# Prologue order, routing 0's picks and weight split, one expert tile, and the order of attention 1 in a four-stage kernel

## The chip, the cores and the metric

The kernel runs on one core of a Trainium2 chip. A core has five engines, each with its own queue of instructions that it executes in order: PE (matrix multiplication), DVE (vector), ACT (scalar functions), POOL (GpSimd) and SP (here only issuing transfers). Engines wait for each other through semaphores. The metric is device microseconds of one execution, the median of several runs.

## The reference, cut to what matters

Two layers work on 4096 tokens of width 256 (64 sequences of 64). Each layer adds a gated cross attention and a gated mixture of experts.

```python
x = x + tanh(g_xattn[0]) * L0_xattn(layernorm(x), ctx, ...)      # 16 query heads, 4 kv heads of 128, RMS norm, rope
x = x + tanh(g_ffn[0])   * L0_ffn(layernorm(x), ...)             # 8 experts, top 2, 256 -> 512 -> 256
x = x + tanh(g_xattn[1]) * L1_xattn(layernorm(x), ctx, mask, ..) # 16 heads of 16, scores clipped, layernorm of the result
x = x + tanh(g_ffn[1])   * L1_ffn(layernorm(x), ...)             # 12 experts, top 2, capacity ceil(4096 / 12 * 1.25)

def L0_ffn(x):                                                    # what routing 0 and experts 0 compute
    top_w, top_i = top_k(x @ gate, 2); top_w = softmax(top_w)
    return sum over the two of top_w * (silu(x @ w0[e]) * (x @ w1[e])) @ wo[e]
```

## The kernel before, in words

The 4096 tokens are 32 tiles of 128 rows. Five stages follow one another, each a block in which every engine has its own program: `attention0`, `route0`, `experts0`, `attention1`, `experts1`. All weights are split into a high and a low fp16 half, so that a product is three fp16 matmuls (high by high, low by high, high by low). The tokens' residual stays in SBUF as `X`.

**Attention 0.** `RopeTables` makes the sines and cosines in parts: DVE `reduce` (lines 95 to 101), ACT `sines` (111 to 114), SP `store` (119), after which SP loads them tile by tile as `raw`. `WeightSplit` loads pieces of 128x1024 into a ring of slots, ACT makes the high half (`high_only`, L161), DVE the low half (`low_scaled`, L167). There are 6 pieces for wk, wq, wv and 4 for wo before the loop. A tile passes through statistics (DVE L732), xn (L740), x's turn on PE, its high and low halves, the projections k, q, v (PE L521), the rotations (DVE L765, L766), a chain of adds, roots and scales on POOL, turns on PE, scores, and the output. Tile 0 runs alone, then tile 1, then a loop over the rest.

**Routing 0.** From the logits DVE finds the two best experts of each token (`hot`), PE counts ranks and totals, and DVE computes the row `rowf` of each (token, choice) in a list sorted by expert, in 64 columns of 128. To invert it into `index`, 16 picks run: for four columns each, DVE makes `here` (place in the tile) and `token` (tile number, times the token), and PE adds their products into `table`. In between, 24 weight pieces are split: ACT makes the high half, PE computes the remainder into `rest` (4 fp32 and 2 fp16 matmuls), ACT casts it to the low half (L1200).

**Experts 0.** 72 tiles of 128 sorted rows (`J`, made even): POOL gathers the rows (L1315, one indirect transfer a tile), PE turns them (L1341) and multiplies (L1357), SP stores.

**Attention 1.** A software pipeline over 32 tiles written by hand: in pass n an engine works on tile n - l for the lags l = 0 to 6, in the order of its `iteration`. POOL gathers the experts' result rows (L1628), DVE adds them into X (L1819), makes x's statistics and xn, PE projects, DVE caps the scores (L1847, two a tile), ACT takes exponentials, PE weighs, DVE normalizes, and so on to `a_yn` (L1894), its turn on PE and the logits of the next router. SP loads one tile's context per pass (`load_context`, L1589).

## Time and profile before

| what | us |
|---|---|
| median of 3 runs | 1848.91 (1848.89 to 1850.81) |
| the profiled execution | 1847.28 |
| its span, first to last instruction | 1845.5 |
| PE busy / DVE / ACT / POOL | 1687.8 / 1264.2 / 1071.2 / 886.4 |
| attention 0 (to 1001.70) | 1001.7 |
| routing 0 | 75.4 |
| experts 0 | 342.2 |
| attention 1 | 312.0 |
| experts 1 | 114.2 |

Times are counted from the span's first instruction. The stage borders are where one block's last engine ends. "Busy" is the time in which an engine executes; what stands in square brackets behind a row is the idle time of that engine just before it and what ended it.

### The profile page before, as it was taken

The numbers are of one execution on the slowest core, as the hardware profiler recorded it, in microseconds if no ns is written. First come the engines' busy times: TensorE is split into PE (matmuls) and PEld (weight loads), VectorE is DVE, ScalarE is ACT, GpSimd is POOL, SyncE is SP. The second block draws the span as 40 slices with busy tenths as digits, with TensorE's granted clock in tenths as the row PEclk, the third lists the DMA queues.
The fourth block names the chain that finished last, engine by engine and source line by source line (L and its number), as shares of the span: only waits on it lengthen the run. The fifth ranks groups of instructions, "written<-read, shape, count | busy, mean of one in ns | idle before, by whom it ended". The sixth has DMA issues, their size and how long they took to land. (4 is left out here: it accounts for less than half of the span.)

```text
span 1845.5 us, 46691 instructions
## 1 busy us (share of the span) xinstructions
PE 1687.8 (91%) x13766; PEld 1247.8 (68%) x13766; DVE 1264.2 (69%) x2623; ACT 1071.2 (58%) x3154; POOL 886.4 (48%) x1239
## 2 busy tenths in 40 slices
PE   2189999999999999999996989999996899999799
PEld 1167777777777777777774546666664777777477
DVE  5677877877878778778775634444444688888666
ACT  3377777767777777777675633333332556565343
POOL 2167767767777677677670022222221456555000
PEclk9689999999999999999998989999998899999799
DMA  5110101101101101011012621111111111111001
GB/s 174 46 49 26 37 26 30 37 18 37 35 21 37 30 26 37 22 33 37 19 53 88 189 70 60 59 58 58 61 58 43 45 43 43 45 46 40 1 32 61
DMA packets 108739, 89.02 MB, mean 48 GB/s; under 512 B 48129, under 2 KB 99074, under 8 KB 108674
## 3 DMA queue, kind: packets, MB, share of 16 engines
q1 hardware_dynamic: 102146, 70.27, 12.9%
q0 software_dynamic: 6528, 17.83, 3.4%
q8 instruction: 47, 0.77, 0.2%
q14 instruction: 18, 0.15, 0.0%
HBM read 61.84 MB, written 26.21 MB: 48 GB/s over the span
## 5 line engine op out<-in xcount | busy, mean ns | idle before, releaser
L962 ACT ACTIVATE score<-score,nb,rqT 128x128 f32<-128x128 f32 x512 | 224.4, 448 | 1.3 <-DVE nb L788 1.3
L1315 POOL DMA_INDIRECT e_rows<-y,index x72 | 68.2, 947 | 322.2 <-PE e_turn_x L1341 241.8
L434 POOL TENSOR_TENSOR q<-q 128x512 f32<-128x512 f32 x128 | 159.3, 1278 | 19.8 <-DVE q L766 19.8
L805 DVE TENSOR_TENSOR attnT_lo<-outp,attnT_hi 128x512 f16<-128x512 f32 x128 | 87.7, 685 | 104.7 <-ACT attnT_hi L976 104.7
L1417 ACT ACTIVATE e_iThi<-e_turn_i 128x512 f16<-128x512 f32 x72 | 43.0, 597 | 173.2 <-PE e_turn_i L1349 173.2
L636 PE MATMUL outp<-wo_hi,attnT_hi 128*128 128x256 f16 x512 | 139.9, 273 | 1.4 <-DVE attnT_lo L805 1.4
L636 PE MATMUL outp<-wo_lo,attnT_hi 128*128 128x256 f16 x512 | 139.6, 273 | 0.0
L636 PE MATMUL outp<-wo_hi,attnT_lo 128*128 128x256 f16 x512 | 139.6, 273 | 0.0
L626 PE MATMUL outp<-PT,v 128*128 128x256 f32 x512 | 131.9, 380 | 3.8 <-DVE attnT_lo L805 3.8
L603 PE MATMUL score<-kT,qT 128*128 128x128 f32 x1024 | 135.2, 275 | 0.0
L603 PEld LDWEIGHTS score<-kT,qT 128*128 128x128 f32 x1024 | 126.9, 192 | 1.7
L927 ACT ACTIVATE proj<-proj 128x128 f32<-128x128 f32 x256 | 69.1, 270 | 78.3 <-DVE k L766 72.6
L962 ACT ACTIVATION_READ_ACCUMULATOR score<-score,nb,rqT 128x1 f32 x512 | 114.3, 223 | 0.0
L1357 PE MATMUL e_up<-e_w_hi,e_xThi 128*128 x288 | 110.1, 382 | 1.1 <-DVE e_xTlo L1436 1.1
L1357 PE MATMUL e_up<-e_w_lo,e_xThi 128*128 x288 | 110.2, 383 | 0.0
L1357 PE MATMUL e_up<-e_w_hi,e_xTlo 128*128 x288 | 110.2, 383 | 0.0
L460 POOL TENSOR_TENSOR rq<-rq,half_neg 128x8 f32<-128x8 f32 x64 | 105.1, 1642 | 5.0
L434 POOL TENSOR_TENSOR k<-k 128x512 f32<-128x512 f32 x64 | 84.5, 1320 | 44.8 <-DVE k L766 44.8
L626 PEld LDWEIGHTS outp<-PT,v 128*128 128x128 f32 x512 | 89.8, 191 | 15.3 <-ACT PT L970 2.9
L521 PE MATMUL proj<-wq_hi,kv_hi 128*128 128x512 f16 x256 | 96.9, 378 | 0.7 <-ACT sq L933 0.6
L521 PE MATMUL proj<-wq_hi,kv_lo 128*128 128x512 f16 x256 | 97.0, 379 | 0.0
L521 PE MATMUL proj<-wq_lo,kv_hi 128*128 128x512 f16 x256 | 97.0, 379 | 0.0
(327 smaller groups left out, 5302.4 us busy)
## 6 DMA issues: line engine op xcount, KB each, us to landing
sorted<-e_result SPq DMA_DIRECT2D x72, 128.0 KB, 1.7
split_b_stage<-in_e_w SPq DMA_DIRECT2D x16, 512.0 KB, 4.4
raw<-rope_tables SPq DMA_DIRECT2D x192, 32.0 KB, 2.0
xt<-in_x SPq DMA_DIRECT2D x32, 128.0 KB, 2.3
ctx<-in_ctxT SPq DMA_DIRECT2D x32, 128.0 KB, 2.2
rope_tables<-table SPq DMA_DIRECT2D x4, 1024.0 KB, 4.4
xres<-in_x SPq DMA_DIRECT2D x32, 128.0 KB, 2.1
y<-yn SPq DMA_DIRECT2D x32, 128.0 KB, 1.7
```

The source lines that it names most:

```text
L434: pool.tensor_tensor(y, y, z, ALU.add).then_inc(po_add, 1)
L460: pool.tensor_tensor(rq[:, part], rq[:, part], half_neg[:, part], ALU.pow).then_inc(po_r, 1)
L521: i = pe.matmul(out, left(c, a), right(c, b), start=(n == 0), stop=(n == len(steps) - 1))
L603: i = pe.matmul(score[w % 2][:, m * P:(m + 1) * P], qT[:, b, h:h + 2, :], kT[:, b, h // GROUP, :], start=True, stop=True)
L626: i = pe.matmul(outp[:, k * 256:(k + 1) * 256], v[:, b, g * HD0:(g + 1) * HD0], PT[:, w % 2, 2 * k:2 * k + 2, :], start=True, stop=True)
L636: i = pe.matmul(outp[:, 0:D], attnT[a][:, h, :, :], wo[b][:, h * D:(h + 1) * D], start=(h == 0 and a == b), stop=(h == H0 - 1 and a == 1))
L805: dve.tensor_tensor(attnT[1][:, part, w // 2, :], outp[:, :].rearrange("p (h s) -> p h s", h=2 * GROUP), attnT[0][:, part, w // 2, :], ALU ...
L927: i = act.activation(y, y, ACT.Square, accum_out=ssk[:, n * KV0 + h:n * KV0 + h + 1])
L962: i = act.activation(part, part, ACT.Exp, bias=nb[:, w % 2, m:m + 1], scale=rqT[:, w // 2, pair:pair + 1], accum_out=es[:, w % 2, m:m + 1])
L1315: pool.indirect_dma_start(rows[:, t % SLOTS, :], None, y1, bass.IndirectOffsetOnAxis(ap=index[:, t:t + 1], axis=0)).then_inc(rows_in[t % S ...
L1357: i = pe.matmul(bank[:, 0:width], left[a][:, k, c * P:(c + 1) * P], right[b][:, bass.ds(e * (chunks * width) + c * width, width)], start=( ...
L1417: act.activation(iT[0][:, 1 - k, :], turn_i[1 - k][:, :], ACT.Copy).then_inc(ac_i, 1)
```

## The change

1. **Prologue of attention 0.** The first part of the rope tables covers 2 tiles (4 of 64 columns) instead of 8 tiles; the other parts are 16, 16, 16 and 12 columns. SP loads wk's piece first, then tile 0's x and context, then the constants, then the five other pieces. Iteration 0 is written out on each engine, with the weight splits, the second rope part and wo's first high halves between its steps. The staging ring has 6 slots, and the late weights are loaded at once.
2. **Routing 0.** A pick is 8 short DVE instructions with per-partition scalars instead of 3 broadcast ones; the loop is unrolled, with 3 buffers. The weight of the choice, `dest`, `behind` and `expert` move behind the picks. Of the 24 pieces every third (8) is split by POOL: it scales the staged piece in place and subtracts the high half. PE has 16 remainders left, placed anew. At the end POOL issues the first four gathers of experts 0.
3. **Experts 0** runs 71 tiles.
4. **Attention 1.** `LAGS` is 10, the order of each engine is new and finer, `yn` moves from DVE to ACT (with a shift that POOL computes), and a context is loaded one pass earlier.

```diff
-    TILES = 8
+    FIRST, TILES = 2, 8
...
-        self.parts = [slice(k, min(2 * NT, k + n)) for k in range(0, 2 * NT, n)]
+        edges = [0, *range(2 * self.FIRST, 2 * NT, n), 2 * NT]
+        self.parts = [slice(*part) for part in zip(edges, edges[1:])]
...
-            split.load(sp, 0, FIRST)
+            split.load(sp, 0, K)
...
             rope.prepare(dve)
             rope.reduce(dve, 0)
-            split.low_scaled(dve, 0, QKV)
-            iteration(0, None, None)
+            split.low_scaled(dve, 0, K)
+            statistics(0)
+            standard_x(0)
+            split.low_scaled(dve, K, 2)
+            low_x(0)
+            split.low_scaled(dve, 2, 3)
+            rope.reduce(dve, 1)
+            split.low_scaled(dve, 3, QKV)
+            rotate(0, "k0")
...
+            split.high_only(act, 0, K)
             rope.sines(act, 0)
+            high_context(0)
+            split.high_only(act, K, 2)
+            high_x(0)
             split.high_only(act, 2, QKV)
-            iteration(0, None, None)
-            split.high_only(act, QKV, ALL)
-            for k in range(1, len(rope.parts)):
+            rope.sines(act, 1)
...
+            split.high_only(act, QKV, ALL - 2)
...
+    @staticmethod
+    def by_pool(n):
+        return n % 3 == 2
+
+    @staticmethod
+    def turn(n):
+
+        return n // 3 if n % 3 == 2 else n // 3 * 2 + n % 3
```

```diff
+            for r in range(R):
+                if r >= DEEP:
+                    dve.wait_ge(pe_pick, r - DEEP + 1)
+                for q in range(4):
+                    b = r * 4 + q
+                    dve.tensor_scalar(here[:, r % DEEP, q, :], consts["count"][:, 0:P], place_of[:, b:b + 1], None,
+                                      ALU.is_equal)
+                    i = dve.tensor_scalar(token[:, r % DEEP, q, :], consts["count"][:, 0:J], tile_of[:, b:b + 1],
+                                          consts["token"][:, b:b + 1], ALU.is_equal, ALU.mult)
+                i.then_inc(dv_pick, 1)
...
+            chain(dve.tensor_tensor(behind[:, :, :], end[:, :].unsqueeze(1).broadcast_to([P, J, E0]),
+                                    consts["count"][:, 0:J].unsqueeze(2).broadcast_to([P, J, E0]), ALU.is_le))
+            dve.wait_ge(pe_pick, R)
+            dve.tensor_copy(index[:, :], table[:, 0:J]).then_inc(dv_hot, 1)
...
+            chain(dve.tensor_copy(dest[:, :, :].rearrange("p k t -> p (k t)"), rowf[:, :]))
...
+            dve.wait_ge(ac_const, EXP)
...
+        @block.gpsimd
+        def _(pool):
+            for n in range(2, N, 3):
+                j, slot = split.turn(n), split.slot(n)
+
+                pool.wait_ge(split.high_made, n + 1)
+                pool.tensor_scalar(slot, slot, WSCALE, None, ALU.mult).then_inc(po_part, 1)
+                pool.wait_ge(po_part, 2 * j + 1)
+                pool.tensor_tensor(split.pieces[n][2], slot, split.pieces[n][1], ALU.subtract).then_inc(po_part, 1)
+            pool.wait_ge(dv_hot, INDEX)
+            for k in range(len(rows_in)):
+                pool.indirect_dma_start(rows[:, k, :], None, y1, bass.IndirectOffsetOnAxis(ap=index[:, k:k + 1], axis=0)
+                                        ).then_inc(rows_in[k], 16)
...
+            M = len(turned)
+            FIRST = 5
+            remainder(0)
+            pe.wait_ge(dv_hot, HOT)
             pe.matmul(rank[:, :], consts["before"][:, :], hot16[:, :], start=True, stop=True).then_inc(pe_count, 1)
...
+            for i in range(1, FIRST):
+                remainder(i)
+            i = FIRST
             for r in range(R):
                 pick(r)
-                if FIRST + r < N:
-                    remainder(FIRST + r)
...
+                if r % 3 == 2 and i < M:
+                    remainder(i)
+                    i += 1
+            for i in range(i, M):
+                remainder(i)
```

```diff
+            step(J - 2, J // 2 - 1, 1, True, True, True)
+            step(J - 1, J // 2, 0, True, True, False)
+            step(J, J // 2, 1, False, True, False)
...
-    LAGS = 6
+    LAGS = 10
...
-                    sp.wait_ge(e_v, last(1, t - 1, 1))
-                    sp.sem_inc(s_turn, 1)
+                    sp.wait_ge(e_v, last(1, t - 2, 1))
+                    sp.sem_inc(step, 1)
...
             def root_y(t):
                 pool.wait_ge(v_sty, last(2, t, 2))
-                power(2, p_ry, t, 2)
+                if not (isinstance(t, int) and t == 0):
+                    pool.wait_ge(a_sy, last(1, t - 1, 1))
+                power(2, p_ry, t, 3)
+                move(2, p_ry, t)
...
 
+            def standard_y(t):
+                act.wait_ge(p_ry, last(3, t, 3))
+                if not (isinstance(t, int) and t == 0):
+                    act.wait_ge(e_y, last(1, t - 1, 1))
+                act.activation(yn[:, :], row(t), ACT.Identity, bias=shift[:, 2:3], scale=rstd[:, 2:3]).then_inc(a_sy, 1)
...
             def iteration(g, odd):
+                if g[8] is not None:
+                    high_y(g[8])
                 if g[5] is not None:
-                    high_y(g[5])
+                    turned_context(g[5])
+                if g[4] is not None:
+                    exponentials(g[4], 0)
                 if g[3] is not None:
-                    exponentials(g[3], 1)
+                    keep_query(g[3])
+                if g[4] is not None:
+                    exponentials(g[4], 1)
+                if g[3] is not None:
+                    keep_key(g[3])
+                if g[7] is not None:
+                    standard_y(g[7])
                 if g[2] is not None:
-                    keep_query(g[2])
-                    keep_key(g[2])
-                if g[1] is not None:
-                    high_x(g[1])
+                    high_x(g[2])
                 if g[3] is not None:
-                    turned_context(g[3])
-                if g[2] is not None:
-                    keep_value(g[2])
-                    exponentials(g[2], 0)
...
-    sorted0 = scratch("sorted0", J * P)
+    sorted0 = scratch("sorted0", (J - 1) * P)
```

On DVE, at the program's start: what stood ahead of tile 0's first steps before (`turns` and `angle` are the rope part, `wk_lo`, `wq_lo`, `wv_lo` the low halves, `stats` to `xn` tile 0).

```order
L95 TENSOR_TENSOR angle<-pos_f,freq 128x1024
L97 TENSOR_SCALAR turns<-angle 128x1024
L98 TENSOR_SCALAR turns<-turns 128x1024
L100 SCALAR_TENSOR_TENSOR angle<-turns,angle 128x1024 x3
L101 TENSOR_SCALAR angle<-angle 128x1024
L167 SCALAR_TENSOR_TENSOR wk_lo<-split_a_stage,wk_hi 128x1024
L167 SCALAR_TENSOR_TENSOR wq_lo<-split_a_stage,wq_hi 128x1024 x4
L167 SCALAR_TENSOR_TENSOR wv_lo<-split_a_stage,wv_hi 128x1024
L730 ISA
L732 BN_STATS stats<-xt 128x6
L734 BN_AGGR mv<-stats 128x2
L740 TENSOR_SCALAR xn<-xt,mv,rstd 128x256
```

And what stands there now, from the end of the first rope part to the start of the second:

```order
L99 TENSOR_SCALAR turns<-turns 128x256
L101 SCALAR_TENSOR_TENSOR angle<-turns,angle 128x256 x3
L102 TENSOR_SCALAR angle<-angle 128x256
L169 SCALAR_TENSOR_TENSOR wk_lo<-split_a_stage,wk_hi 128x1024
L768 ISA
L770 BN_STATS stats<-xt 128x6
L772 BN_AGGR mv<-stats 128x2
L778 TENSOR_SCALAR xn<-xt,mv,rstd 128x256
L169 SCALAR_TENSOR_TENSOR wq_lo<-split_a_stage,wq_hi 128x1024
L783 TENSOR_TENSOR kv_lo<-turnA,kv_hi 128x2x128
L169 SCALAR_TENSOR_TENSOR wq_lo<-split_a_stage,wq_hi 128x1024
L96 TENSOR_TENSOR angle<-pos_f,freq 128x1024
```

Tile 0's steps stand behind the first of six low halves now, and the first rope part has 256 elements a row instead of 1024; a part of 1024 follows behind the third low half.

On PE, at the start of routing 0 (`r_rest` is a piece's remainder, `r_rank` and `r_total` the counts), before:

```order
L1228 MATMUL r_rest<-split_b_stage,r_scaled 128x512 x2
L1231 MATMUL r_rest<-e_w_hi,r_minus 128x512 x2
L1228 MATMUL r_rest<-split_b_stage,r_scaled 128x512 x2
L1231 MATMUL r_rest<-e_w_hi,r_minus 128x512 x2
L1247 MATMUL r_rank<-r_hot,before 128x512
L1248 MATMUL r_total<-r_hot,ones 128x512
```

In the changed kernel the place reads:

```order
L1333 MATMUL r_rest<-split_b_stage,r_scaled 128x512 x2
L1336 MATMUL r_rest<-e_w_hi,r_minus 128x512 x2
L1351 MATMUL r_rank<-r_hot,before 128x512
L1352 MATMUL r_total<-r_hot,ones 128x512
L1333 MATMUL r_rest<-split_b_stage,r_scaled 128x512 x2
L1336 MATMUL r_rest<-e_w_hi,r_minus 128x512 x2
L1333 MATMUL r_rest<-split_b_stage,r_scaled 128x512 x2
```

The counts stand behind one remainder now, where two stood. On DVE, between the sorted row `r_rowf` and the picks (`r_here`, `r_token`), before:

```order
L1158 CAST dest<-r_rowf 128x64
L1160 TENSOR_TENSOR r_behind<-r_end,count 128x576
L1162 TENSOR_REDUCE r_expf<-r_behind 128x72
L1163 TENSOR_SCALAR r_expf<-r_expf 128x72
L1164 CAST expert<-r_expf 128x72
L1166 TENSOR_SCALAR r_tile_of<-r_rowf 128x64
L1167 TENSOR_SCALAR r_tile_of<-r_tile_of 128x64
L1168 SCALAR_TENSOR_TENSOR r_place_of<-r_tile_of,r_rowf 128x64
L1173 UNCONDITIONAL_BRANCH
L1173 ISA
L1179 ISA
L1179 TENSOR_TENSOR r_here<-count,r_place_of 128x512
```

In the changed kernel, from `r_rowf` on:

```order
L1248 TENSOR_REDUCE r_rowf<-r_row 128x64
L1250 TENSOR_SCALAR r_tile_of<-r_rowf 128x64
L1251 TENSOR_SCALAR r_tile_of<-r_tile_of 128x64
L1252 SCALAR_TENSOR_TENSOR r_place_of<-r_tile_of,r_rowf 128x64
L1260 TENSOR_SCALAR r_here<-count,r_place_of 128x128
L1262 TENSOR_SCALAR r_token<-count,r_tile_of,token 128x72
```

`dest`, `r_behind`, `r_expf` and `expert` have left this place, the loop's branch is gone, and a pick begins with short instructions.

On ACT, in attention 1: one pass behind the loop before (`yThi` is y's high half, `a_E` exponentials, `a_qT` and `a_kz` query and key, `a_xThi` x's high half, `a_cxT` the result's turn, `a_vz` the values):

```order
L2014 ACTIVATE yThi<-a_turn 128x2x128
L1964 ACTIVATE a_E<-a_E 128x512
L1971 ACTIVATE a_qT<-a_proj,a_bq 128x128 x2
L1981 ACTIVATE a_kz<-a_proj,a_key_bias,a_key_scale 128x2x64 x4
L2000 ACTIVATE a_xThi<-a_turn 128x256
L2008 ACTIVATE a_cxT<-a_fin,a_bv 128x128 x2
L1992 ACTIVATE a_vz<-a_proj 64x16x16 x2
L1964 ACTIVATE a_E<-a_E 128x512
```

In the changed kernel a pass reads:

```order
L2143 ACTIVATE yThi<-a_turn 128x2x128
L2137 ACTIVATE a_cxT<-a_fin,a_bv 128x128 x2
L2093 ACTIVATE a_E<-a_E 128x512
L2100 ACTIVATE a_qT<-a_proj,a_bq 128x128 x2
L2093 ACTIVATE a_E<-a_E 128x512
L2110 ACTIVATE a_kz<-a_proj,a_key_bias,a_key_scale 128x2x64 x4
L2088 ACTIVATE a_yn<-X,a_shift,a_rstd 128x256
L2129 ACTIVATE a_xThi<-a_turn 128x256
L2121 ACTIVATE a_vz<-a_proj 64x16x16 x2
```

`a_yn` stands in ACT's pass now, `a_cxT` has moved ahead of the exponentials, and the two exponentials stand on either side of the query.

## Rows read from the trace of the kernel before

**Rows 1.** Busy time by stretch: length, PE, PEld, DVE, ACT, POOL, clock, DMA share, GB/s.
```profile
122.20:941.30 819.10, 819.10 (x5801) 623.53 (x5800) 638.63 (x1249) 606.32 (x2088) 589.18 (x783) 1.00 0.12 32
1001.70:1077.10 75.40, 69.17 (x274) 38.16 (x274) 39.40 (x92) 48.10 (x51) 0.00 (x0) 0.94 0.54 167
1419.30:1731.30 312.00, 266.61 (x4160) 223.77 (x4160) 236.29 (x650) 168.87 (x450) 167.25 (x294) 0.94 0.14 41
```

**Rows 2.** Timeline of DVE at the start: start, duration, instruction, idle before and releaser.
```profile
3.40 1.23 DVE L95 TENSOR_TENSOR angle<-pos_f,freq 128x1024 f32<-128x1024 f32 x1
...
28.75 1.22 DVE L167 SCALAR_TENSOR_TENSOR wv_lo<-split_a_stage,wv_hi 128x1024 f16<-128x1024 f32 x1 [9.20 <-ACT wv_hi L161]
29.89 0.42 DVE L732 BATCH_NORM_STATS2 stats<-xt 128x6 f32<-128x256 f32 x1
```

**Rows 3.** Timeline of DVE and POOL from the first rotation to wo's low halves.
```profile
37.50 0.69 DVE L765 TENSOR_TENSOR k<-proj,tab 128x512 f32<-128x512 f32 x1 [3.63 <-PE proj L521]
...
53.14 1.64 POOL L460 TENSOR_TENSOR rq<-rq,half_neg 128x8 f32<-128x8 f32 x1
...
57.44 4.63 DVE L167 SCALAR_TENSOR_TENSOR wo_lo<-split_a_stage,wo_hi 128x1024 f16<-128x1024 f32 x4 [8.82 <-ACT wo_hi L161]
```

**Rows 4.** Timeline of DVE at the fourth rope part and the second tile's start.
```profile
82.57 1.23 DVE L95 TENSOR_TENSOR angle<-pos_f,freq 128x1024 f32<-128x1024 f32 x1 [3.11 <-ACT table L114]
...
94.71 0.43 DVE L732 BATCH_NORM_STATS2 stats<-xt 128x6 f32<-128x256 f32 x1 [4.96 <-ACT tgate L1046]
```

**Rows 5.** Groups by line in routing 0, ACT: count, busy us, mean ns, idle before.
```profile
L161 ACT ACTIVATE e_w_hi<-split_b_stage 128x1024 f16<-128x1024 f32 x16 | 16.8, 1049 | 3.5 <-DMA split_b_stage<-in_e_w 3.5
...
L1200 ACT ACTIVATE e_w_lo<-r_rest 128x1024 f16<-128x1024 f32 x16 | 16.4, 1024 | 14.0 <-PE r_rest L1231 14.0
```

**Rows 6.** Timeline of DVE and PE in routing 0.
```profile
1013.67 0.18 DVE L1132 TENSOR_SCALAR r_m<-r_diff 128x32 f32<-128x32 f32 x1 [6.35 <-ACT r_diff L1208]
...
1021.28 0.19 DVE L1158 CAST dest<-r_rowf 128x64 int32<-128x64 f32 x1
...
1023.55 0.19 DVE L1166 TENSOR_SCALAR r_tile_of<-r_rowf 128x64 f32<-128x64 f32 x1
...
1030.03 1.01 PE L1238 MATMUL r_table<-r_token,r_here 128*128 128x72 f32 x8
1030.87 1.93 PE L1228 MATMUL r_rest<-split_b_stage,r_scaled 128*128 128x512 f32 x4
1033.07 1.01 PE L1238 MATMUL r_table<-r_token,r_here 128*128 128x72 f32 x8
```

**Rows 7.** Timeline of PE, the first turn of experts 0.
```profile
1081.33 0.69 PE L1341 MATMUL e_turn_x<-ident,e_rows 128*128 128x128 f32 x2 [5.51 <-DMA e_rows<-y,index]
```

**Rows 8.** Groups of POOL by line: count, busy us, mean ns, idle before.
```profile
L434 POOL TENSOR_TENSOR q<-q 128x512 f32<-128x512 f32 x128 | 159.3, 1278 | 19.8 <-DVE q L766 19.8
L1315 POOL DMA_INDIRECT e_rows<-y,index x72 | 68.2, 947 | 322.2 <-PE e_turn_x L1341 241.8 <-POOLq L1089 79.2 <-issue 1.2
```

**Rows 9.** Busy time of one expert tile, and of 30 tiles of attention 1.
```profile
1382.99:1387.54 4.55, 4.55 (x31) 3.04 (x30) 2.30 (x5) 1.47 (x3) 0.94 (x1) 1.00 0.22 53
1446.18:1710.71 264.53, 241.72 (x3893) 204.03 (x3893) 215.28 (x591) 156.33 (x419) 149.74 (x261) 1.00 0.15 43
```

**Rows 10.** Waits in attention 1: total us, times, longest.
```profile
PE a_proj L1680 <- DMA a_cT<-context_parts: 14.6, 26, 0.6
```

**Rows 11.** Timeline of DVE and POOL in attention 1, three places.
```profile
1430.29 0.73 POOL L1655 TENSOR_TENSOR X<-X,a_beta 128x256 f32<-128x256 f32 x1
1430.86 0.48 DVE L1819 SCALAR_TENSOR_TENSOR X<-a_rows,a_share,X 128x256 f32<-128x256 f32 x1 [0.96 <-DMA a_rows<-sorted,a_now]
...
1456.47 0.41 DVE L1894 TENSOR_SCALAR a_yn<-X,a_mv,a_rstd 128x256 f32<-128x256 f32 x1
...
1580.04 0.72 POOL L1655 TENSOR_TENSOR X<-X,a_beta 128x256 f32 x1
1580.09 0.82 DVE L1894 TENSOR_SCALAR a_yn<-X,a_mv,a_rstd 128x256 f32 x1
```

More of the change, by code:

```diff
@@ L369, in _ @@
             load(1)
-            for k in range(1, len(rope.parts)):
+            for k in range(2, len(rope.parts)):
                 rope.store(sp, k)
@@ L1197, in low @@
             def low(n):
-                act.wait_ge(pe_rest, n + 1)
-                act.activation(split.pieces[n][2], rest[n % 2][:, :], ACT.Copy).then_inc(split.low_made, 1)
-            for n in range(len(split.pieces)):
+                i = split.turn(n)
+                act.wait_ge(pe_rest, i + 1)
+                act.activation(split.pieces[n][2], rest[i % 2][:, :], ACT.Copy).then_inc(split.low_made, 1)
+            for n in range(N):
                 split.high_only(act, n, n + 1)
-                if n >= 1:
+                if n >= 1 and not split.by_pool(n - 1):
```

383 lines of the change are left out of this document (217 added, 166 removed).

## The prediction

> **What bounds the kernel now.** I read the stages first (busy time per stretch), because a change in four places must be judged in each place by itself. In the rest of attention 0 PE is busy for all of 819.10 us [rows 1]; nothing that only loads weights earlier can pay there, so the all-at-once loading of the later pieces is costed at nothing: SP issues them, under a PE that is full. In routing 0 PE is busy 69.17 of 75.40 us, in attention 1 266.61 of 312.00 [rows 1]. The first 94.7 us are a chain of short work on one tile; there I read the timeline. It shows DVE making the first quarter of the rope angles at 3.40 and splitting weights until 28.75 + 1.22, and only then the first statistics at 29.89 [rows 2] and the first rotation at 37.50 [rows 3]. Later DVE stands idle 8.82 us until wo is there (57.44), then runs the three other parts of the angles, from about 62 (57.44 + 4.63) to the second tile's start at 94.71, from where the loop is steady [rows 3, 4].
>
> **The change, part by part.** Times are those of the profiled execution (1847.28 us, span 1845.5), which lies 1.6 below the median shown, 1848.91; I add my sum to the median.
>
> *Prologue.* The first part falls to 4 of 64 columns, the statistics and x's split move ahead of four fifths of the weight splits, and 16 columns move into the shadow before the first rotation. What leaves DVE's way ahead of the projections: three quarters of the first angle part, 5.4 of 7.2 (a cycle of parts is 10.3, half of 62 to 82.57, of which DVE idles 3.11 [rows 3, 4]); a 16-column part, 7.2, comes in before the rotations. The projections no longer wait for all six low pieces but for one. Counting DVE's new list one after the other (4-column part 1.8, statistics, xn and x's low half together 1.5, set by the 0.42 of the statistics, six pieces at 1.22 = 7.3 [rows 2], 16-column part 7.2, start 3.4, and about 7 of loads and hand-offs that the list meets) gives the first rotation at about 28.5 for 37.50: -9. Behind it the POOL chain is unchanged in length (I allow +1, since the tables now sit beside DVE's splits), and wo's high halves are issued partly before the chain ends, so wo's low halves end about 3.7 after it where they now end 7.3 after (57.44 + 4.63 = 62.07 against 53.14 + 1.64 = 54.78 [rows 3]): -3.6. Three parts of 16 columns were left (one every 10.3); now 16, 16 and 12 are left: the last is a quarter shorter on DVE and ACT, -2.1. Sum -13.5. Bounds: -17 if the hand-offs cost nothing, -8 if the loads of x and the context, which stand behind more of SP's issues, come no earlier than half of the way.
>
> *Routing 0.* Now PE does 24 remainders and 16 picks back to back: a pick 0.84, a piece 2.20 (1030.03, 1030.87, 1033.07 [rows 6]). After, 16 remainders stay and ACT's lows (1.02) fall by 8 of 24, its highs (1.05) don't [rows 5]. Rank and total stand right behind the first remainder, the chain on DVE no longer waits 6.35 us for the exponential (1013.67 [rows 6]), and 2.3 us of it (1021.28 to 1023.55, dest to expert) go behind the picks: picks start on PE at about 1020.9, when five remainders are done, instead of about 1027 (3.04 before 1030.03). Then 16 picks and 5 remainders, 14 + 11 = 25: 1045.9. Then ACT is what is last: nine highs and seven lows, 9 x 1.05 + 7 x 1.02 = 16.6 [rows 5] from the remainder before the last pick: 1061.5, with the last high at 1060.5. Behind that high POOL has its last piece, then four gathers, then experts start. No row shows POOL on 1024 columns. Its add of 512 takes 1.28 [rows 8], so a subtraction of 1024 at most 2.56, I take 2.35; its scaling reads one operand, between 1.0 and 2.6, I take 1.4: 3.75 a piece (bounds 3.4 to 5.1), and 8 pieces, 30 us, fit. Four gathers at 0.95 [rows 8], with an issue each, I set at 5 us. So the first turn would come at 1069.6, against 1081.33 [rows 7]: -11.7.
>
> That holds only if DVE and POOL don't hinder each other. Rows on this: DVE's TENSOR_SCALAR of 128x256 with two pointer operands, the form of the new picks, takes 0.41 alone (1456.47) and 0.82 beside a POOL add of 0.72 that began 0.05 before it (1580.09, 1580.04) [rows 11]: it waited nearly the whole POOL instruction. A SCALAR_TENSOR_TENSOR with two operands in SBUF at 1430.86 kept its 0.48 beside POOL's add of 0.73 at 1430.29 [rows 11]. So each of the 128 short picks can stand behind a POOL instruction of 1.4 or 2.35 us. While the picks run (28 us) POOL does about four pieces, 15 us; DVE needs 16 picks x 4 x (0.22 + 0.21 - 0.07), about 23 us, between ends of 17 and 28 (the nearest rows: 0.17 to 0.41). Blocked for most of those 15 us, the picks take 8.7 to 14 us longer, and all behind them too: -3 to +3. I choose -3, since the picks' form is that of the blocked row.
>
> The Trainium skill, in "SBUF — State Buffer", section "Who interferes with whom", says that tensor_scalar can hold the port pair shared with GpSimd and that whoever comes second is fully blocked; the trace agrees for TENSOR_SCALAR (0.82 for 0.41). The same section of the Trainium skill says that an instruction with two SBUF inputs also contends with a GpSimd instruction that reads SBUF; the row at 1430.86 doesn't show it. By that rule the routing would give nothing; with no contention at all it would give -11.7.
>
> *71 expert tiles.* A tile takes 4.55 us with PE full [rows 9], and one is dropped: -4.6. Stores and gathers shrink with it. Bounds: -4 to -5.
>
> *Attention 1.* A tile takes 264.53/30 = 8.82, of which PE is busy 241.72/30 = 8.06 [rows 9]. The rest is PE waiting; 14.6 us, 26 times, for the context's transfer [rows 10], which is issued only when value(t-1) is done and is now issued a whole pass earlier. DVE is busy 7.18 a tile and loses yn (0.4 alone, 0.82 blocked, [rows 11]); ACT gains it (0.42, on 5.2) and POOL a third small operation (about 0.3, on 5.0). With ten lags every hand-off has a pass in which to land. I take 8.1 a tile: -0.7 x 30 = -21. At both ends: the fill is deeper (+2.5, between 0 and +6), the drain after the last scores shorter by the finer order (-3, between -4 and +5); together about nothing. Bounds: -27 (8.05 and both ends good) and -8 (8.45, half of PE's waits remain, and 3 us lost at the ends).
>
> Sum: -13.5 - 3 - 4.6 - 21 = -42: 1848.9 - 42 = about **1807 us**.
>
> **Rivals.**
> - *The block doesn't bite in routing.* Half of the picks' time on POOL may fall where DVE waits for PE anyway. Then the whole -11.7: 1798. For it: the picks now have three buffers. Chance 0.22.
> - *Attention 1 gets half.* PE's waits then move from the context to another hand-off, e.g. keep_query or the block of DVE's caps (0.7 each) behind POOL's add_beta, as yn is now. 8.45 a tile: -11 for -21, about 1818. Chance 0.17.
> - *Attention 1 gets nothing.* Each engine walks its list in order, and a list that fits 8.8 as before would give 1829. Chance 0.06.
> - *A ring in attention 1, slower than before.* yn on ACT waits for POOL's root, POOL's next root waits for ACT's yn, and ACT's high half waits for PE's turn of yn, ahead of the exponentials that PE's weighing needs. If this loop of four engines, and not PE's sum, sets the tile, its price is (tile - 8.82) x 30; the other parts give 21, so it decides from 9.5 us a tile on; at 10, 1863. Against it: the loop has ten passes to close in, and its members are under 1 us each. Chance 0.03.
> - *Rule rival: POOL and DVE block each other also with two-input operations.* Then the prologue's tables and DVE's splits (two inputs each) stand one behind another, and so do POOL's pieces and the chain: prologue -10, routing +3: about 1817 in all. Against it the 0.48 at 1430.86 [rows 11]. Chance 0.07. It is the Trainium skill's rule on two SBUF inputs, named above.
>
> **How the numbers follow.** Forecast 0.45, the others as given. The forecast's own terms make 1800 to 1816. To hold eight in ten the range takes in the unblocked routing at its best (prologue -17 with it: 1792) and attention 1 with half or less (1828): **1792 to 1828**. Faster by over 0.2% (3.7 us, about what a measurement of this kernel can tell from no change): every case but the ring and a mishap in two parts at once, 0.95; within 0.2%: 0.02; slower: 0.03.
>
> **What would show it.** Prologue: first rotation near 28.5 and the first statistics of the second tile near 81. Routing: first DVE pick near 1018 less what the prologue saved; DVE's 128-column picks at 0.22 or at 1 to 2 us where they lie beside a POOL instruction; POOL's pieces at 1.4 and 2.35; the first turn of experts 79.6 us after the stage's start now (1081.33 less 1001.70), 76.6 after by the forecast and 68 to 83 by the bounds. Experts: 71 tiles of 4.55. Attention 1: caps 8.1 apart, PE's wait for the context gone. The prediction is wrong if the caps stand 8.6 or more apart, or if POOL's pieces take more than 5 us, for then POOL and not ACT ends the routing (8 pieces, 40 us, with the last only behind the last high).

## The result: faster, by less than half of the forecast

The changed kernel takes 1830.46 us (median of four runs, 1828.56 to 1832.38), the kernel before 1848.90 in the same runs: a ratio of 0.990 (0.9883 to 0.9917), 18.4 us less, where 42 were forecast with 1828 as the upper end. The sign was right, the size wasn't. In the two profiled executions the span falls from 1845.50 to 1827.87, and these 17.6 us can be put down stage by stage. Each border below is the start of one instruction on the timeline: DVE's first rotation, the first statistics of the second tile, PE's first remainder, the first turn of experts 0; then the end of the last expert result, the start of the second score tile's cap on DVE, the start of the last one's, and the end of DVE's last work on the logits.

| stage (us) | before | after | difference | forecast |
|---|---|---|---|---|
| start to first rotation | 37.50 | 31.50 | -6.00 | -9 |
| first rotation to second tile | 57.21 | 54.57 | -2.64 | -4.7 |
| second tile to first remainder (attention 0) | 910.83 | 913.22 | +2.39 | 0 |
| first remainder to first turn (routing 0) | 75.79 | 85.47 | **+9.68** | -3 |
| first turn to last result (experts) | 335.67 | 331.09 | -4.58 | -4.6 |
| to attention 1's second cap (fill) | 29.18 | 31.39 | +2.2 | +2.5 |
| 30 tiles of attention 1 | 264.53 | 242.93 | -21.60 | -21 |
| last cap to the end of attention 1 (drain) | 17.97 | 21.36 | +3.4 | -3 |
| what follows | 116.82 | 116.34 | -0.5 | 0 |

The experts came as forecast, and attention 1's tiles within 1 us; its two ends, taken as nothing together, cost 5.6 us, so that the stage gave 16.0 for 21. The prologue gave two thirds of its term (8.6 of 13.5) and lost some of it again; routing 0 lost where it was to gain. Of the 25 us between the forecast column and the measured one, 12.7 lie in the routing, 6.4 in the drain, 5.1 in the prologue and 2.4 in the rest of attention 0.

The busy time by stretch, with the columns of [rows 1], for the routing, two stretches in it, attention 1's steady part and its drain in the changed kernel:

```profile
999.29:1084.76 85.47, 60.48 (x226) 35.07 (x227) 51.33 (x164) 38.85 (x41) 43.44 (x20) 0.80 0.44 143
1021.37:1030.07 8.70, 8.70 (x29) 6.45 (x30) 8.41 (x40) 0.00 (x0) 0.00 (x0) 0.50 0.00 0
1043.86:1050.84 6.98, 6.85 (x21) 4.40 (x21) 6.72 (x32) 0.00 (x0) 0.00 (x0) 0.54 0.32 117
1447.24:1690.17 242.93, 242.93 (x3875) 206.20 (x3876) 189.26 (x548) 165.50 (x444) 155.87 (x287) 1.00 0.16 46
1690.17:1711.60 21.43, 13.69 (x88) 8.98 (x87) 9.66 (x29) 6.50 (x15) 5.10 (x14) 0.56 0.00 1
```

In the steady part PE is now busy in all of its 242.93 us, 8.10 a tile for 8.82 [rows 9]. In the routing PE's mean granted clock is 0.80 (0.94 in [rows 1]), and POOL, idle before, is busy 43.44 us.

The prologue, on the timelines of DVE, SP and POOL (start, duration, instruction, idle before it and what ended that); they answer to [rows 3, 4]:

```profile
31.50 0.69 DVE L803 TENSOR_TENSOR k<-proj,tab 128x512 f32<-128x512 f32 x1 [1.23 <-issue]
53.18 2.36 DVE L169 SCALAR_TENSOR_TENSOR wo_lo<-split_a_stage,wo_hi 128x1024 f16<-128x1024 f32 x2 [6.10 <-ACT wo_hi L163]
86.07 0.43 DVE L770 BATCH_NORM_STATS2 stats<-xt 128x6 f32<-128x256 f32 x1 [4.32 <-ACT tgate L1117]
```
```profile
10.88 0.66 SPq L120 DMA_DIRECT2D rope_tables<-table  x1
20.19 0.56 SPq L356 DMA_DIRECT2D raw<-rope_tables  x1
```
```profile
25.41 0.98 POOL L426 TENSOR_TENSOR tab<-raw,qw 128x128 f32<-128x128 f32 x1 [9.96 <-DMA raw<-rope_tables]
26.35 1.44 POOL L428 TENSOR_TENSOR tab<-raw,qw 128x128 f32<-128x128 f32 x1
...
30.54 0.45 POOL L426 TENSOR_TENSOR tab<-raw,kw 128x128 f32<-128x128 f32 x1
...
49.12 1.64 POOL L465 TENSOR_TENSOR rq<-rq,half_neg 128x8 f32<-128x8 f32 x1
```

The tables of the first rotation can't start before 25.41: POOL waited 9.96 us for the angles, which SP stored at 10.88 behind five weight pieces and read back at 20.19. From 26.35 on a table takes 1.44 us; the last two, where DVE no longer works beside POOL, take 0.45. The row at 49.12 is the end of POOL's chain.

The routing on the timelines of POOL, DVE and PE, in the changed kernel; DVE's and PE's rows answer to [rows 6, 7]:

```profile
1008.67 2.13 POOL L1288 TENSOR_TENSOR e_w_lo<-split_b_stage,e_w_hi 128x1024 f16<-128x1024 f32 x1
1011.19 2.79 POOL L1286 TENSOR_SCALAR split_b_stage<-split_b_stage 128x1024 f32<-128x1024 f32 x1 [0.39 <-ACT e_w_hi L163]
1014.06 2.18 POOL L1288 TENSOR_TENSOR e_w_lo<-split_b_stage,e_w_hi 128x1024 f16<-128x1024 f32 x1
1016.21 2.85 POOL L1286 TENSOR_SCALAR split_b_stage<-split_b_stage 128x1024 f32<-128x1024 f32 x1
1019.14 2.12 POOL L1288 TENSOR_TENSOR e_w_lo<-split_b_stage,e_w_hi 128x1024 f16<-128x1024 f32 x1
...
1074.32 2.12 POOL L1288 TENSOR_TENSOR e_wo_lo<-split_b_stage,e_wo_hi 128x1024 f16<-128x1024 f32 x1
1076.62 1.22 POOL L1291 DMA_INDIRECT e_rows<-y,index  x1 [0.18 <-POOL e_wo_lo L1288]
...
1080.66 0.95 POOL L1291 DMA_INDIRECT e_rows<-y,index  x1 [0.31 <-issue]
```
```profile
1008.82 0.69 DVE L1243 TENSOR_TENSOR r_row<-r_row,r_rank 128x512 f32<-128x512 f32 x1
1009.54 1.80 DVE L1244 TENSOR_TENSOR r_row<-r_row,r_base 128x512 f32<-128x512 f32 x1
1011.38 1.41 DVE L1246 TENSOR_TENSOR r_row<-r_row,r_hot 128x512 f32<-128x512 f32 x1
...
1014.29 2.03 DVE L1252 SCALAR_TENSOR_TENSOR r_place_of<-r_tile_of,r_rowf 128x64 f32<-128x64 f32 x1
1016.35 0.97 DVE L1260 TENSOR_SCALAR r_here<-count,r_place_of 128x128 f32<-128x128 f32 x1
...
1019.10 2.22 DVE L1262 TENSOR_SCALAR r_token<-count,r_tile_of,token 128x72 f32<-128x72 f32 x1
1021.24 0.27 DVE L1260 TENSOR_SCALAR r_here<-count,r_place_of 128x128 f32<-128x128 f32 x1
1021.43 0.31 DVE L1262 TENSOR_SCALAR r_token<-count,r_tile_of,token 128x72 f32<-128x72 f32 x1
1021.66 0.27 DVE L1260 TENSOR_SCALAR r_here<-count,r_place_of 128x128 f32<-128x128 f32 x1
```
```profile
1021.37 5.40 PE L1343 MATMUL r_table<-r_token,r_here 128*128 128x72 f32 x24 [7.48 <-DVE r_token L1262]
1026.56 3.71 PE L1333 MATMUL r_rest<-split_b_stage,r_scaled 128*128 128x512 f32 x4
...
1030.82 2.79 PE L1343 MATMUL r_table<-r_token,r_here 128*128 128x72 f32 x24
1033.45 1.93 PE L1333 MATMUL r_rest<-split_b_stage,r_scaled 128*128 128x512 f32 x4
...
1084.76 0.66 PE L1449 MATMUL e_turn_x<-ident,e_rows 128*128 128x128 f32 x2 [13.51 <-DVEq L1540]
```

A piece on POOL takes 2.8 + 2.13 = 4.95 us, not 3.75. The three longest rows on DVE end 0.06 to 0.54 us behind one of POOL's subtractions: 1009.54 + 1.80 = 1011.34 behind 1008.67 + 2.13 = 1010.80, 1014.29 + 2.03 = 1016.32 behind 1014.06 + 2.18 = 1016.24, 1019.10 + 2.22 = 1021.32 behind 1019.14 + 2.12 = 1021.26. The add at 1008.82 lies wholly beside the first of these subtractions and takes its 0.69 all the same; of its two inputs one, `r_rank`, is in PSUM, the memory that matmuls write to. PE stands idle 7.48 us for the picks' columns, and then runs everything at twice its time: 24 matmuls in 5.40 where the same 24 take 2.79 at 1030.82, a remainder in 3.71 where the next takes 1.93. POOL's last piece ends at 1076.44, the fourth gather is issued by 1081.61, and the first turn comes only at 1084.76.

### The profile page after: what moved, and what is told of

It reads as the page before. It is cut to its first block and busy times, and to the rows that moved or that the text cites. A ratio compares the mean times of both kernels' runs of the same rounds, so it can differ in the third digit from the quotient of the medians.

```text
span 1827.9 us, 46576 instructions
## 1 busy us (share of the span) xinstructions
PE 1685.0 (92%) x13688; PEld 1248.7 (68%) x13688; DVE 1257.0 (69%) x2674; ACT 1073.6 (59%) x3178; POOL 938.6 (51%) x1286
## 5 line engine op out<-in xcount | busy, mean ns | idle before, releaser
L1421 POOL DMA_INDIRECT e_rows<-y,index x67 | 63.5, 947 | 242.9 <-PE e_turn_x L1449 242.9
L1736 POOL DMA_INDIRECT a_rows<-sorted,a_now x64 | 63.8, 997 | 73.6 <-DVE X L1930 63.0
```

The lines of the kernel that those rows point to most:

```text
L1421: pool.indirect_dma_start(rows[:, t % SLOTS, :], None, y1, bass.IndirectOffsetOnAxis(ap=index[:, t:t + 1], axis=0)).then_inc(rows_in[t % S ...
L1736: pool.indirect_dma_start(rows[:, k, :], None, sorted0, bass.IndirectOffsetOnAxis(ap=now[:, k:k + 1], axis=0)).then_inc(rows_in[k], 16)
```

## The experiments

Every kernel below computes the whole reference. The routing is the start of the first remainder to the first turn of experts 0, the tile is a thirtieth of the stretch between the second and the last cap; both as in the table above, from one profiled execution each. The ratio is to the kernel before, in the same set of runs on one chip; its medians there were 1849.88 (e1 to e4), 1848.64 (e5 to e8) and 1849.51 (e9 to e11).

| kernel | first rotation | second tile | first remainder | routing | tile | drain | time | ratio, 95% |
|---|---|---|---|---|---|---|---|---|
| before | 37.50 | 94.71 | 1005.54 | 75.79 | 8.82 | 17.97 | 1848.90 | 1 |
| changed | 31.50 | 86.07 | 999.29 | 85.47 | 8.10 | 21.36 | 1830.46 | 0.9883-0.9917 |
| e1 | 31.34 | 86.06 | 999.04 | 75.37 | 8.16 | 18.66 | 1819.10 | 0.9818-0.9852 |
| e2 | 30.59 | 85.62 | 999.27 | 81.90 | 8.09 | 18.14 | 1823.19 | 0.9842-0.9891 |
| e3 | 31.34 | 86.31 | 999.73 | 74.03 | 8.16 | 20.88 | 1818.47 | 0.9811-0.9844 |
| e4 | 31.41 | 85.94 | 999.08 | 68.03 | 8.10 | 18.57 | 1808.54 | 0.9754-0.9791 |
| e5 | 30.82 | 86.15 | 999.79 | 85.65 | 9.02 | 20.22 | 1857.66 | 1.0032-1.0070 |
| e6 | 31.09 | 87.47 | 1001.51 | 85.63 | 8.10 | 21.62 | 1831.78 | 0.9884-0.9922 |
| e7 | 29.53 | 84.91 | 998.46 | 68.87 | 8.10 | 21.40 | 1812.65 | 0.9770-0.9821 |
| e8 | 26.01 | 82.47 | 993.24 | 68.99 | 8.10 | 21.40 | 1805.54 | 0.9739-0.9792 |
| e9 | 37.88 | 95.08 | 1006.11 | 75.79 | 8.65 | 17.31 | 1842.28 | 0.9950-0.9978 |
| e10 | 31.18 | 87.21 | 1001.20 | 77.65 | 8.09 | 17.93 | 1821.61 | 0.9842-0.9872 |
| e11 | 25.22 | 83.12 | 994.39 | 67.90 | 8.10 | 22.14 | 1806.86 | 0.9750-0.9777 |

The theory for the routing: POOL's work and the order of the picks cost more than the shorter picks give, by the blocks on DVE, by PE's idle time with its lower clock, and by the gathers at the end. The rival: the short picks themselves, or the weights' loads, are what is slow, and POOL only shows it.

**e1: the routing of before in the changed kernel.**

```diff
-def route0(nc, NT, J, logits, consts, dest, weight, expert, index, weights, ident, y1, rows, rows_in):
+def route0(nc, NT, J, logits, consts, dest, weight, expert, index, weights, ident):
...
-        split = TurnedSplit(nc, ctx, "split_b", weights, 6)
...
+        split = WeightSplit(nc, ctx, "split_b", weights, 5)
...
-            for t in range(SLOTS, J):
-                pool.wait_ge(pe_x, done(t, SLOTS))
+            for t in range(J):
+                if t >= SLOTS:
+                    pool.wait_ge(pe_x, done(t, SLOTS))
```

> Routing 0 of the kernel before (broadcast picks, no piece on POOL, gathers in experts 0) inside the changed kernel; 71 tiles, the prologue and attention 1 stay changed. All theories: the first turn of experts 0 comes 75.8 us after the first remainder again, where the changed kernel needs 85.5, and the total falls by about 9.7 us to about 1821. If the total falls by much less, the lost time of routing 0 was covered elsewhere and routing isn't the cause of the miss.

Measured: 1819.10, a routing of 75.37. The 10.1 us less there come back in the total, which falls by 11.4; of what follows, the drain is 2.7 shorter and the 30 tiles are 1.8 longer. The new routing 0 is a loss of its own.

**e2: the four gathers back at the start of experts 0.**

```diff
-            pool.wait_ge(dv_hot, INDEX)
-            for k in range(len(rows_in)):
-                pool.indirect_dma_start(rows[:, k, :], None, y1, ...).then_inc(rows_in[k], 16)
             pool.wait_ge(po_part, 2 * (N // 3))
```

> The changed kernel with the first four gathers back in experts 0. Theory (POOL's drain at the block's end waits 6.9 us for the gathers' descriptors and holds the barrier): the first turn comes 81 to 82 us after the first remainder for 85.5, total -3.6 us, about 1827. Rival (the gathers' landing is what takes the time, where they stand doesn't matter): 0 to +1.3 us.

Measured: 81.90. The timelines of POOL and PE in e2:

```profile
1078.04 1.22 POOL L1418 DMA_INDIRECT e_rows<-y,index  x1 [1.31 <-POOLq L1180]
1081.17 0.69 PE L1446 MATMUL e_turn_x<-ident,e_rows 128*128 128x128 f32 x2 [9.62 <-DMA e_rows<-y,index]
```

The first gather starts 1.42 us later than in the changed kernel (1076.62), and the turn that needs it 3.6 us earlier, 3.1 us behind it and not 8.1. In the changed kernel the four gathers stand ahead of the end of the routing's block, and all engines wait there until POOL is through: its drain at the block's end shows in the trace's records from 1076.64 to 1083.55. A gather that is started early but must be finished before a common border is not early.

**e3: no piece on POOL; e4: four pieces on POOL, far apart; e10: eight as in the change, but one remainder behind each pick.** All three have e2's gathers.

```diff
     def by_pool(n):
-        return n % 3 == 2
+        return n in ()                   # e3; e4: (9, 14, 18, 22); e10: n % 3 == 2
...
-            FIRST = 5
+            FIRST = 8                    # e4: 7; e10: 5
...
-                if r % 3 == 2 and i < M:
+                if i < M:
```

> The changed kernel with short picks, but no piece on POOL: all 24 remainders on PE, eight ahead of the picks and one behind each pick, gathers in experts 0. Theory (POOL's long instructions block DVE's short ones): DVE's adds and scalars in the chain return to 0.69 and 0.2, every 128-column pick takes 0.27, PE is full, first turn 73 to 76 us after the first remainder, total about 1819 to 1821. Rival (the short picks themselves are too slow, 1.7 us of DVE each): gaps on PE ahead of picks, first turn 80 or more, total 1825 or more.

> Four pieces on POOL (9, 14, 18, 22) instead of eight, none while DVE works out the rows, seven remainders ahead of the picks and one behind each, gathers in experts 0. Theory (the block costs time only where DVE has no slack): DVE's picks are blocked about 4 us a piece, but a pick and a remainder give 3 us for 1.7 of DVE, so PE stays nearly full with 20 remainders: first turn 66 to 71 us after the first remainder, total 1812 to 1817. Rival (any POOL piece starves PE): first turn 76 or more, total 1822 or more.

> The changed kernel with all eight pieces on POOL, but one remainder behind each pick instead of one behind three, and the gathers in experts 0. Theory (what costs is that POOL's blocks meet DVE where PE has nothing else to do; and three early pieces meet DVE's chain): the first pick is still late, about 22 us after the first remainder, but DVE has more slack behind it: first turn 72 to 78 us for 81.9 with three picks a remainder. Rival (the number of pieces on POOL alone decides): 80 to 82.

Measured: 74.03, 68.03 and 77.65. The same three instructions of DVE as above, in e3, with POOL idle:

```profile
1009.15 0.69 DVE L1244 TENSOR_TENSOR r_row<-r_row,r_base 128x512 f32<-128x512 f32 x1
1009.88 0.69 DVE L1246 TENSOR_TENSOR r_row<-r_row,r_hot 128x512 f32<-128x512 f32 x1
...
1011.78 0.23 DVE L1252 SCALAR_TENSOR_TENSOR r_place_of<-r_tile_of,r_rowf 128x64 f32<-128x64 f32 x1
```

They take 0.69, 0.69 and 0.23 for 1.80, 1.41 and 2.03, and the first pick on DVE comes 12.3 us behind the first remainder for 17.1 (1016.35 - 999.29). Of these 4.8 us the three two-input instructions make 3.6; two TENSOR_SCALARs of the chain make the rest (1.02 for 0.17 and 0.48 for 0.20). That is the block, shown by taking POOL away. In e4 POOL's first piece starts at 1021.99, when the chain is over, and PE alternates picks and remainders at its full clock (busy time of the routing, then PE's timeline):

```profile
999.08:1067.11 68.03, 60.16 (x250) 34.38 (x250) 52.78 (x164) 43.39 (x45) 23.33 (x11) 0.93 0.54 180
```
```profile
1016.69 1.01 PE L1339 MATMUL r_table<-r_token,r_here 128*128 128x72 f32 x8
1017.53 1.93 PE L1329 MATMUL r_rest<-split_b_stage,r_scaled 128*128 128x512 f32 x4
...
1067.11 0.69 PE L1446 MATMUL e_turn_x<-ident,e_rows 128*128 128x128 f32 x2 [7.49 <-DMA e_rows<-y,index]
```

PE's busy time is that of the changed kernel (60.16 for 60.48), the clock 0.93 for 0.80, and the length 17.4 us less. From the changed kernel to e4 the routing falls by 3.6 for the gathers (e2), 4.3 for the order of the picks (e10 against e2) and 9.6 for POOL's pieces, half as many and none of them beside the chain or at the end (e4 against e10, which also differ in seven remainders ahead of the picks for five; the number and the place of the pieces were not tried apart). The rival on the short picks falls with e3 and e4, which have them all. What pieces on POOL are worth is shown by e3 against e4: all 24 on PE and ACT are 6 us slower than 20 there and four on POOL. e4's total lies below the expected 1812 to 1817, since its drain is 2.8 and its fill 1.4 shorter than the changed kernel's.

**e5: the changed attention 1 with the old wait of the context's load; e9: the kernel before with the new wait.**

```diff
-                sp.wait_ge(e_v, last(1, t - 2, 1))   # e5: changed kernel; e9 is the reverse, in before
+                sp.wait_ge(e_v, last(1, t - 1, 1))
```

> The changed kernel, but the load of a context in attention 1 waits for value(t-1) again instead of value(t-2). Theory (the context's transfer was the wait that PE paid): the caps stand 8.5 to 8.8 us apart for 8.10, total +12 to +21 us against the changed kernel. Rival (the order and the ten lags alone fill PE): 8.1, total unchanged within 3 us.

> The kernel before with one line of the change: SP loads a context of attention 1 when value(t-2), not value(t-1), is done. Theory (the transfer was most of PE's wait): the caps stand 8.1 to 8.4 us apart for 8.82, total -13 to -21 us against before, so about 1828 to 1836. Rival (the old order has other waits that take its place): 8.6 or more, total -7 us or less.

Measured: tiles of 9.02 and 8.65, where before has 8.82 and both together 8.10. e5 went beyond its theory's 8.5 to 8.8 and, with 27.2 us more than the changed kernel, beyond its +12 to +21. Busy time of the steady part in e5 and in e9, then the waits (total, times, longest): one row of e5, and one of e9 behind the same row of before:

```profile
1447.92:1718.40 270.48, 241.36 (x3875) 201.29 (x3875) 181.45 (x549) 165.44 (x444) 148.37 (x287) 1.00 0.14 42
```
```profile
1446.80:1706.30 259.50, 252.25 (x3893) 214.32 (x3893) 217.08 (x590) 156.43 (x419) 149.31 (x261) 0.97 0.15 43
```
```profile
PEld a_proj L1791 <- DMA a_cT<-context_parts: 25.4, 22, 1.6
```
```profile
ACT a_xThi L2000 <- PE a_turn L1696: 48.7, 30, 1.6
```
```profile
ACT a_xThi L2000 <- PE a_turn L1696: 57.8, 30, 3.2
```

With the finer order and the old wait PE waits for the context, 25.4 us on its load side alone, and the kernel is 0.5% slower than before. With the old order and the new wait the context is gone from PE's waits ([rows 10] had it), and PE's idle time falls from 22.81 us to 7.25 (264.53 - 241.72 and 259.50 - 252.25). But its busy time grows by 10.5 with the same 3893 matmuls, ACT's wait for PE's turn of x grows from 48.7 to 57.8, and a tile gains only 0.17. Part of this is PE's clock: in two of fifteen equal stretches of e9's steady part, 17.3 us each, the granted clock is 0.80 and 0.70, with tiles of 11.15 and 12.00, though PE was never idle for more than 0.5 us at a time in the 10 us before; in between, tiles of 8.1 and 8.84 alternate, 8.47 on the average. The expectation of e9's theory (8.1 to 8.4, -13 to -21) missed by either number; its rival was right, with -7.2 us in all. Neither half gives more than half of the gain; the pair gives it, to the point where PE is full. In the new order the ten lags and the sequence of steps were not tried apart.

**e6: yn back on DVE.**

```diff
-                act.activation(yn[:, :], row(t), ACT.Identity, bias=shift[:, 2:3], scale=rstd[:, 2:3])
+                dve.tensor_scalar(yn[:, :], row(t), mv[:, 2, 0:1], rstd[:, 2:3], ALU.subtract, ALU.mult)
```

> The changed kernel, but yn is made by DVE again, in the middle of its pass; POOL's third operation stays, unused. Theory (PE is full in attention 1 and DVE has 1.8 us of slack a tile): caps 8.10 apart, total unchanged within 3 us. Rival (taking yn from DVE is what shortened the tile, through its block behind POOL's add): 8.4 to 8.8 us apart, total +9 to +21 us.

Measured: 8.10, and a total like the changed kernel's. The move of yn to ACT, which the prediction counted among the reasons for 8.1, gives nothing: PE is full with it or without.

**e7: the angles stored ahead of the five weight pieces; e8: the second part of the angles later as well.** Both on e4; in e8 ACT's sines and SP's store of that part move with it.

```diff
                     load_constants()
+                    rope.store(sp, 0)
                     split.load(sp, K, QKV)
-                    rope.store(sp, 0)
...
-            rope.reduce(dve, 1)              # e8: no longer between the weight splits,
...
-            split.low_scaled(dve, QKV, ALL)
+            split.low_scaled(dve, QKV, ALL - 2)
+            rope.reduce(dve, 1)              # but where DVE waits for wo
+            split.low_scaled(dve, ALL - 2, ALL)
```

> On the kernel with four spread pieces: SP stores the first rope part ahead of the five later weight pieces instead of behind them. Theory (the store's landing, 9.3 us behind 2.5 MB of weights, made the tables late): tables start near 19 for 25.4, but the second rope part and the splits still stand ahead of the rotation on DVE: first rotation 29 to 30.5 for 31.4, second tile 1 to 2.5 us earlier. Rival (the splits arrive later by as much): nothing or a loss of 2 us.

> As the run before it, and the second rope part moves from between the splits to where DVE waits for wo, behind the first two low halves of wo. Theory (7.1 us of rope work stood ahead of the rotation while DVE idles 6.1 us later): first rotation 22.5 to 25, second tile's start 78.5 to 81 for 85.9, total -5 to -7 against the kernel with four spread pieces. Rival (POOL's chain or wo's loads set the end): second tile earlier by less than 3 us.

Measured: the first rotation at 29.53 and 26.01, the second tile at 84.91 and 82.47. So SP's place cost about 2 us at the rotation and 1.0 at the second tile, the part in front of the rotation 3.5 and 2.4. e8 missed all its numbers: the second tile came behind the expected 78.5 to 81, the total fell by 3.0 against e4 for 5 to 7, and the rotation stands behind 22.5 to 25, since the next wait took over (timelines of POOL and DVE in e8):

```profile
22.50 1.36 POOL L425 TENSOR_TENSOR tab<-raw,qw 128x128 f32<-128x128 f32 x1 [8.83 <-DMA raw<-rope_tables]
26.01 0.69 DVE L802 TENSOR_TENSOR k<-proj,tab 128x512 f32<-128x512 f32 x1 [2.46 <-POOL tab L427]
```

POOL still waits 8.83 us for the angles from memory, and DVE for POOL's tables. e7's total did not fall, 1812.65 for e4's 1808.54, for a reason outside the prologue: its drain took 21.40 us for 18.57, and its fill 1.3 more. e8 has the same drain and fill, and so only 3.0 in the total of the 5.8 by which its first remainder is earlier than e4's.

**e11: five pieces on POOL (8, 12, 15, 18, 21), 6 lows ahead, with e8's prologue.**

```diff
-        return n in (9, 14, 18, 22)
+        return n in (8, 12, 15, 18, 21)
...
-            FIRST = 7
+            FIRST = 6
```

> The best guess from the runs so far: five spread pieces on POOL (8, 12, 15, 18, 21), six remainders ahead of the picks, gathers in experts 0, the first rope part stored early and the second moved to DVE's wait. Theory: PE has one piece less, 2.2 us, and a first turn 65 to 68 us after the first remainder; total 1799 to 1806, the spread coming from the ends of attention 1. Rival (the fifth piece takes DVE's last slack): 69 us or more, 1806 or more.

Measured: a routing of 67.90, and 1806.86, 0.9 above the expected range, with a drain of 22.14: level with e8. e8 and e11 are 2.3 to 2.4% faster than the kernel before, some 24 us faster than the change as it was made.

## Why the prediction was wrong

**The step that failed is the routing's -3, with its bounds of -11.7 and +3.** Measured +9.68. The walk for it was laid out without blocks and came to 67.9 us from the stage's start to the first turn, and 8.7 were added for blocked picks. From the same point (3.84 us ahead of the first remainder, as in before) the changed kernel takes 89.3, 21.4 more than the unblocked walk and 12.7 more than the forecast with its 8.7. (The walk's own last terms, 1060.5 + 3.75 + 5, give 1069.25 and not 1069.6.) They lie in three places; the 8.7 belong to the second, so that what the forecast lacked is 6.7, 2.2 and 3.8:

- *Up to the first pick on PE*: 25.9 for 19.2, +6.7. Here the row at 1430.86 was misread. The prediction took SCALAR_TENSOR_TENSOR's 0.48 beside POOL's add as "not blocked", but in [rows 11] that add ends at 1430.29 + 0.73 = 1431.02, 0.16 us behind DVE's start: there was hardly anything to be blocked by. So the chain behind rank and total, much of it on two operands in SBUF, was laid out free of POOL, and 4.8 us of the 6.7 are its blocks (12.3 in e3 for 17.1). This is what the Trainium skill says in "SBUF — State Buffer", section "Who interferes with whom", that a DVE instruction with two SBUF inputs contends with a GpSimd instruction that reads SBUF; the trace agrees, 2.03 for 0.23. The rest of the 6.7 lies in the first pick's eight instructions, which take 5.0 us (1016.35 to 1021.32) for 1.7 without a block. The rule's rival, with a chance of 0.07 and 1817, had the mechanism and too small a price: its +3 counted the blocks and nothing behind them.
- *From the first pick to the last*: 35.9 for 25, +10.9, of which the forecast had 8.7 as blocked picks. PE runs 8.70 us from 1021.37, behind its wait of 7.48, and 6.98 from 1043.86, behind one of 2.38, at or near the lower of its two clock levels (granted 0.50 and 0.54, where 0.50 is 1.2 GHz of 2.4): half of the two stretches and the second wait are 10.2. Beside the blocks the cause is an order that the prediction didn't weigh: with three picks to a remainder PE needs 3 x 0.84 + 2.20 = 4.7 us and DVE 3 x 1.68 = 5.0 (four columns at 0.42, unblocked, by the starts 1021.24 and 1021.66; 1.44 a pick was taken), so DVE is ahead of PE nowhere, and every block on DVE is a wait on PE, after which PE is slow as well. With one pick to a remainder PE needs 3.0 and DVE 1.7; this order alone, with the eight pieces as they were, gives back 4.3 (e10 against e2).
- *From the last pick to the first turn*: 27.5 for 23.7, +3.8. POOL's last three pieces stand one behind the other from 1061.57 to 1076.44, 4.95 each, and PE's last remainder was done at 1071.25. The prediction named the condition, pieces over 5 us; at 4.95 POOL was last already. The rest is the gathers' 8.3 us for 5, the border behind them (e2: 3.6).

Of the two terms of a piece, the subtraction (2.35, measured 2.13) was near, the scaling (1.4, measured 2.8) beyond the upper end of its 1.0 to 2.6: reading one operand instead of two didn't make it cheaper, against the reason given.

**The prologue's -13.5 was too large by a third, and some was lost behind it.** The rotation came at 31.50 for 28.5. DVE's list ended at 30.27, its last splits taking 1.44 to 1.48 for 1.22 beside POOL's tables, and these 1.44 for 0.45: the two-input block again. The last tables came 1.2 us behind it, since the angles were stored behind five weight pieces (e7 takes 2 us off the rotation). POOL's chain grew by 2.0 for 1 (to 49.12 + 1.64 = 50.76 from a rotation 6.0 earlier; 54.78 before), wo's lows end 4.8 behind it for 7.3 (-2.5 for -3.6), and the three shorter parts give the forecast -2.1. In sum -8.6 at the second tile, where the forecast's own terms, -9, +1, -3.6 and -2.1, add up to -13.7. 2.4 of it are gone by the first remainder, 0.85 in the second tile (28.34 for 27.49) and 1.5 after attention 0's last statistics (65.78 for 64.25). The prediction had no term for these. In both places PE's granted clock is lower than before: 0.67 for 0.73 in the second tile's first 14 us, 0.72 for 0.81 from the first output matmuls of the last tile to the first remainder. There PE's waits up to these matmuls are those of before, but behind the last of them the matmuls begin slowly (PE's timeline in the changed kernel; 0.27 each later on, and 0.28 and 0.27 from the start before):

```profile
983.38 0.39 PE L655 MATMUL outp<-wo_hi,attnT_hi 128*128 128x256 f16 x1 [1.42 <-DVE attnT_lo L843]
```

e8 has nothing of this loss, 27.36 and 64.31, and its second tile stands as far ahead of the first remainder as before (910.77 for 910.83); e11, with the same prologue, has 27.97 and 64.20. The other kernels with the changed attention 0 take 28.3 to 28.8 and 65.5 to 66.1. What decides the level was not settled.

**Experts: right.** -4.58 for -4.6.

**Attention 1: the tile right, partly for another reason.** 8.10 for 8.1. The context's wait was the right one to take away, but e9 shows that alone it is worth 0.17 a tile, or 0.35 outside its two slow stretches, no more than the half of the rival, and e6 that yn's move is worth nothing; the order and the line are needed together. The fill was right. The drain, forecast at -3, came out at +3.4. The order gives no -3 at either clock level: where PE's clock held, the same code takes 17.9 to 18.7 for the 17.97 of before. The other 3 us are the clock's, as the last section shows.

## What to carry to other kernels

Before work is given to an idle engine, look at which engine its instructions hold up, and what stands on the path there: POOL's help was worth 6 us with four pieces placed beside nothing urgent (e4 against e3), and the routing was 10 us slower than before with eight as the change placed them, 3.6 of it by the gathers. A row counts as evidence that two instructions don't hinder each other only when they overlap for most of their length. And price a wait of PE with what comes behind it: here the matmuls behind the waits of 7.48 and 2.38 us took twice their time, so that an order in which another engine just keeps up with PE was already too slow (4.3 us, e10 against e2).
